# A four-layer block on one core: the last stage's key product and residual rearranged

## The chip, the cores and the metric

The kernel runs on one core of a Trainium2 chip. The metric is device microseconds (us) of one execution; the kernel before has a median of 252.87 us over 3 runs (252.08 to 253.12).

Engines are named as in the profile: PE is TensorE's matrix product and PEld its load of stationary operands, DVE is VectorE, ACT is ScalarE, POOL is GpSimd, SP is SyncE. All data is float32.

## The reference, cut to what matters

Two batches of 256 tokens with 128 channels pass four layers, each added to the running `x` with a tanh gate: cross attention, a mixture of experts, three iterations of slot attention with a GRU cell, and a channel mixing layer. The change touches the last of them and the hand-over to it:

```
x = x + tanh(g_xattn[1]) * slots_after_3_iterations(layernorm(x), ctx)
y = layernorm(x);  y_prev = y shifted by one token, zero in front (per batch)
xr = mu_r*y + (1-mu_r)*y_prev
xk = mu_k*y + (1-mu_k)*y_prev
r  = sigmoid(xr @ W_r.T)
k  = square(relu(xk @ W_k.T))
x  = x + tanh(g_ffn[1]) * r * (k @ W_v.T)
```

`mu_r` and `mu_k` are one number per channel.

## The kernel before, in words

The kernel is written per engine: each engine has its own instruction list, in the order in which it is written, and semaphores (`wait_ge`, `then_inc`) tie the lists together. No planner reorders anything. The stages follow one another; inside a stage the two batches (b = 0, 1) are interleaved by hand.

**Slot iterations.** Each iteration runs on PE (`pe_updates`), ACT (`act_slots`), DVE (`dve_slots`) and POOL (one power of two numbers a partition, line 537). Iteration 0 and the last are written out, the middle one is a hardware loop. An iteration of one batch ends on DVE with `reset` and `kept`, then `renew`: `part` needs ACT's tanh `ncan`, and `sT`, the slots with channels on partitions, needs `part`. Batch 0 leads: in the last iteration DVE's order is renew(0), reset(1), kept(1), renew(1). ACT closes an iteration with `candidate(1)` and opens the next one with `square(1)` (line 672), which needs batch 1's new `sT`.

**Hand-over.** PE turns each batch's `sT` back to tokens on partitions (line 1776, semaphore `t3`) and then runs `spin`, products of constants into a bank that nobody reads. DVE, after both renewals, runs for each batch `residual` (x3 from the turned slots, the gate and x2, line 1040; it ends with a wait for its own completion) and `moments` (mean and variance). POOL takes the power of minus one half, DVE normalises (`ln3`, line 874), PE turns `ln3` to channels on partitions (line 1480) and ACT copies it into `xpad` (line 840), a buffer with one zero column in front of each batch's 256 token columns: `cur` is the slice from column 1, `prev` the slice from column 0.

**Last stage.** DVE computes for each batch xd = cur - prev (line 1291), xk = mu_k*xd + prev and xr = mu_r*xd + prev (line 1294). PE takes, for each batch, the key product of `xk` (line 1785, 256 token columns) and then the receptance product of `xr` (line 1788, two of 128 columns), and after both batches the value products (line 1793). A float32 product appears in the trace as two passes. ACT takes for each batch relu `kr`, square `ka` and tanh `rt`, in this order. DVE multiplies (`ra`, line 1300) and adds x3 (`fin`, line 1303); SP stores each batch when its `fin` is there.

Of the kernel before, what the change touches and what calls it, by code (L numbers as in the profile page):

```python
# [8 lines left out]
ACT = mybir.ActivationFunctionType  # L9
# [4 lines left out]
D = 128  # L14
# [60 lines left out]
def flamingo_kernel(nc, x_in, ctx_in, vec_in, wkq_in, wv_in, rope_in, wo_in, small_in, bo_in, downb_in,  # L75
                    wexp_in, bexp_in, out):
    stack = ExitStack()
    with stack:
# [41 lines left out]

        zve, zr, znm = cve[:, 0:2 * TT], crs[:, 0:2 * TT], cve[:, 2 * TT:3 * TT]
# [114 lines left out]
        xk = sb("xk", T)  # L236
# [9 lines left out]
        def bank(name, n=1):  # L246
# [16 lines left out]
        c_st, c_ve, c_sq, c_pw, c_n, c_tr, c_T, c_h, c_l, pn_s = (sem(n) for n in (  # L263
            "c_st", "c_ve", "c_sq", "c_pw", "c_n", "c_tr", "c_T", "c_h", "c_l", "pn_s"))
        ln_st, ln_ve, ln_pw, ln_n, ln_tr, x_T, x_h, x_l, xb_s, sin_s = (sem(n) for n in (
            "ln_st", "ln_ve", "ln_pw", "ln_n", "ln_tr", "x_T", "x_h", "x_l", "xb_s", "sin_s"))
        z_ve, z_pw, z_nm, sn_n, sn_tr, s0_n, s0_tr = (sem(n) for n in (
            "z_ve", "z_pw", "z_nm", "sn_n", "sn_tr", "s0_n", "s0_tr"))
# [15 lines left out]
        sh_ps, sht_s, shg_s, shu_s, sha_s, sho_s = (sem(n) for n in (  # L284
            "sh_ps", "sht_s", "shg_s", "shu_s", "sha_s", "sho_s"))
# [6 lines left out]
        oa_s, oa_tr, x2_s = (sem(n) for n in ("oa_s", "oa_tr", "x2_s"))  # L292


        def sems(name):
# [6 lines left out]
        t3, x3_s, xp0_s, xp_s, xd_s, xr_s, xk_s, r_ps, k_ps3, ka_s, v_ps3, \  # L302
            rt_s, ra_s, fin_s, out_s = (sem(n) for n in (
                "t3", "x3_s", "xp0_s", "xp_s", "xd_s", "xr_s", "xk_s",
# [135 lines left out]
        def _(pool):  # L440
# [73 lines left out]
            for f in range(2):  # L514
                pool.wait_ge(sht_s, f + 1)
                if f:
                    pool.wait_ge(sho_s, f)
                pool.tensor_scalar(out=sh_a[:, :], in0=sh_t[:, :], scalar1=0.5, scalar2=0.5, op0=ALU.mult,
                                   op1=ALU.add).then_inc(sha_s, 1)
                pool.wait_ge(sha_s, 3 * f + 1)  # L520
                pool.wait_ge(shg_s, f + 1)
                pool.tensor_tensor(out=sh_a[:, :], in0=sh_a[:, :], in1=sh_g[:, :], op=ALU.mult).then_inc(sha_s, 1)
                pool.wait_ge(sha_s, 3 * f + 2)
                pool.wait_ge(shu_s, f + 1)
                pool.tensor_tensor(out=sT_sh[:, f * T:(f + 1) * T], in0=sh_a[:, :], in1=sh_u[:, :],
                                   op=ALU.mult).then_inc(sha_s, 1)
                pool.wait_ge(sha_s, 3 * f + 3)
                pool.engine_nop().then_inc(sho_s, 1)
# [12 lines left out]
            rstd(LN_L + 1)  # L541

        @block.scalar
        def _(act):
# [57 lines left out]
            for dst, done in ((lT, x_T), (l_hi, x_h)):  # L602
                nc.scalar.activation(dst[:, :], bT[:, :], ACT.Identity, bias=vec[:, V_LATB:V_LATB + 1],
                                     scale=vec[:, V_LATG:V_LATG + 1]).then_inc(done, 1)
# [237 lines left out]
            for b in range(B):  # L842
                act.wait_ge(k_ps3, b + 1)
                nc.scalar.activation(kr[:, of(b)], rB[b][:, 0:S], ACT.Relu).then_inc(ka_s, 1)
                act.wait_ge(ka_s, 2 * b + 1)
                nc.scalar.activation(ka[:, of(b)], kr[:, of(b)], ACT.Square).then_inc(ka_s, 1)
                act.wait_ge(r_ps, b + 1)
                nc.scalar.activation(rt[:, of(b)], zB[b][:, 0:S], ACT.Tanh, scale=0.5).then_inc(rt_s, 1)

        @block.vector  # L850
        def _(dve):
# [20 lines left out]
            def normalise(dst, src, mvt, rs, lo, hi, s, off=0):  # L872
# [16 lines left out]
                .then_inc(c_sq, 1)  # L889
            dve.wait_ge(c_sq, 1)  # L890
# [3 lines left out]
            def ctx_low(b):  # L894
                dve.wait_ge(c_h, b + 1)
                cols = slice(b * M, (b + 1) * M)
                v.tensor_tensor(out=c_lo[:, cols], in0=cT[:, cols], in1=c_hi[:, cols].bitcast(F32),
                                op=ALU.subtract).then_inc(c_l, 1)
# [74 lines left out]
            dve.wait_ge(x_h, 1)  # L973
# [178 lines left out]
            for b in range(B):  # L1152
                dve.wait_ge(oa_tr, b + 1)
                residual(x2, (bK, bR)[b][:, 0:S], 2, x1, b, x2_s, b + 1)
                for t in (2 * b, 2 * b + 1):
                    v.bn_stats(xst[:, t * 6:t * 6 + 6], tiles(x2)[:, t, :]).then_inc(ln_st, 1)
                if b:
                    scaled_slots(0)
                for k in range(2):
                    t = 2 * b + k  # L1160
                    dve.wait_ge(ln_st, 2 * TT + 4 * (B + b) + k + 1)
                    v.bn_aggr(xmv[:, t * 2:t * 2 + 2], xst[:, t * 6:t * 6 + 6]).then_inc(ln_st, 1)
                dve.wait_ge(ln_st, 2 * TT + 4 * (B + b) + 4)
                v.tensor_scalar(out=zve[:, 4 * b:4 * b + 2], in0=variances(xmv, 2 * b, 2 * b + 2), scalar1=LN_EPS,
                                scalar2=None, op0=ALU.add).then_inc(z_ve, 1)
                v.tensor_scalar(out=zve[:, 4 * b + 2:4 * b + 4], in0=variances(xmv, 2 * b, 2 * b + 2),
                                scalar1=1.0 + RMS_EPS, scalar2=RMS_EPS * LN_EPS, op0=ALU.mult,
                                op1=ALU.add).then_inc(z_ve, 1)

            def scaled_turned(b):  # L1170
                dve.wait_ge(sn_tr, b + 1)
                v.tensor_copy(sn[b][:, :], work1[b][:, 0:S]).then_inc(sn0_s, 1)

            def slots_turned(b):
                dve.wait_ge(s0_tr, b + 1)
                v.tensor_copy(sT[b][:, :], s0_bank[b]).then_inc(slot_dve[b], DVE_STEPS.index("sn") + 1)
# [65 lines left out]

            def dve_slots(it, first=False, last=False):
# [27 lines left out]
                if not last:  # L1271
                    rms(0, it + 1)
                renew(1, it)

            dve_slots(0, first=True)
# [5 lines left out]
            for b in range(B):  # L1281
                dve.wait_ge(t3, b + 1)
                residual(x3, (bK, bR)[b][:, 0:S], 1, x2, b, x3_s, b + 1)
                moments(x3, b, LN_L, 2)
# [3 lines left out]
            for b in range(B):  # L1288
                prev, cur = xpad[:, b * (S + 1):b * (S + 1) + S], xpad[:, b * (S + 1) + 1:(b + 1) * (S + 1)]
                dve.wait_ge(xp_s, b + 1)  # L1290
                v.tensor_tensor(out=xd[:, of(b)], in0=cur, in1=prev, op=ALU.subtract).then_inc(xd_s, 1)
                dve.wait_ge(xd_s, b + 1)
                for dst, mu, done in ((xk, V_MUK, xk_s), (xr, V_MUR, xr_s)):
                    v.scalar_tensor_tensor(out=dst[:, of(b)], in0=xd[:, of(b)], scalar=vec[:, mu:mu + 1], in1=prev,
                                           op0=ALU.mult, op1=ALU.add).then_inc(done, 1)
# [11 lines left out]
        def _(pe):  # L1307
# [371 lines left out]
            turn_slots(sn_t, 0, work1[0][:, 0:S], sn_n, sn_tr)  # L1679
            turn_slots(s0_t, 0, s0_bank[0], s0_n, s0_tr)  # L1680
# [73 lines left out]
            turn_slots(sn_t, 1, work1[1][:, 0:S], sn_n, sn_tr)  # L1754
            turn_slots(s0_t, 1, s0_bank[1], s0_n, s0_tr)
# [24 lines left out]
            for b in range(B):  # L1780
                turn_tokens(ln3, b, work1[b], 2 * TT)
            spin(work1[0][:, 512:1024], 0, 256)
            for b in range(B):
                pe.wait_ge(xk_s, b + 1)
                mm(rB[b][:, 0:S], w("wk"), xk[:, of(b)]).then_inc(k_ps3, 1)
                pe.wait_ge(xr_s, b + 1)
                for k in range(2):
                    last = mm(zB[b][:, k * D:(k + 1) * D], xr[:, b * S + k * P:b * S + (k + 1) * P], w("wr"))
                last.then_inc(r_ps, 1)
            for b in range(B):  # L1790
# [4 lines left out]
                last.then_inc(v_ps3, 1)  # L1795

# [50 lines left out]
```

## Time and profile before

| | |
|---|---|
| median of 3 runs | 252.87 us (252.08 to 253.12) |
| the profiled execution | 253.42 us, of which the span from the first to the last instruction is 251.1 us |
| mean granted clock of TensorE | 0.992 |
| PE, PEld busy | 226.6 us (90%), 170.1 us (68%) |
| DVE, ACT, POOL busy | 187.0 us (74%), 125.1 us (50%), 31.2 us (12%) |
| chain that ended last, by engine | PE 68%, DVE 15%, ACT 7%, DMA 4%, issue 3%, POOL 1% |

Each row of the timeline is one instruction, or several of one kind merged (xN): start in us from the span's start, duration in us, engine, line, operation, written tile <- read tiles, shapes, and in brackets the engine's idle time before it with what ended it. The chain is followed back from the last instruction; "issue" in it is time in which the engine waited for nothing that the profile shows.

### The profile page before, as it was taken

To read this page: it belongs to the slowest core of one execution; us is meant where nothing else is said; L and a number is where in the kernel's file an instruction comes from. 1 tells how busy PE (TensorE), PEld (TensorE's weight loads), DVE (VectorE), ACT (ScalarE), POOL (GpSimd) and SP (SyncE) were. 2 spreads that over 40 slices of the span, in tenths; PEclk is the share of its full clock that TensorE was granted. 3 is DMA by queue.
4 is the path that set the end of the run, shared out by engine and by line. 5 is a ranking of instruction groups with operands and counts; after the bars stand their busy time and mean duration, and the time that the engine had idled before them with its cause. 6 is when DMAs were issued, how large, how long until landed. Compare 5 with 4: busy or idle time off the path is not lost.

```text
span 251.1 us, 6115 instructions
## 1 busy us (share of the span) xinstructions
PE 226.6 (90%) x2342; PEld 170.1 (68%) x2342; DVE 187.0 (74%) x430; ACT 125.1 (50%) x264; POOL 31.2 (12%) x47
## 2 busy tenths in 40 slices
PE   7799899969999999999789899999779989889883
PEld 2477688858988888989423456555458869679542
DVE  2998689849898988734499987899568368456693
ACT  2578456636656676711641033343247648637613
POOL 3672300000000000001372000000030020030020
PEclk9999999997999999999999999999999999999999
DMA  6916396999723313200999935600000000000001
GB/s 173 383 42 232 130 270 160 314 299 258 228 110 127 116 62 121 87 3 0 319 315 313 303 91 166 170 0 3 0 0 3 3 0 0 3 0 0 0 0 43
DMA packets 10627, 30.43 MB, mean 121 GB/s; under 512 B 1632, under 2 KB 2416, under 8 KB 10480
## 3 DMA queue, kind: packets, MB, share of 16 engines
q1 hardware_dynamic: 10176, 29.51, 36.9%
q10 hardware_dynamic: 432, 0.67, 0.8%
q8 instruction: 12, 0.20, 0.3%
q14 instruction: 7, 0.06, 0.1%
HBM read 21.46 MB, written 0.26 MB: 86 GB/s over the span
## 4 chain that ended last, share of the span: by engine, by line
PE 68%; DVE 15%; ACT 7%; DMA 4%; issue 3%; POOL 1%; POOLq 0%; DVEq 0%; ACTq 0%
PE bS L1309 29%; PE bV L1309 17%; PE bK L1309 7%; PE bR L1309 6%; DMA vals<-v_sb 4%; PE bT L1309 4%; DVE work L1070 2%; DVE top L1068 2%; PE bT L1597 2%; PE bT L1426 1%; ACT tz L786 1%; ACT utok L772 1%; ACT s_t L751 1%; DVE ln L874 1%; DVE cn_t L874 1%
## 5 line engine op out<-in xcount | busy, mean ns | idle before, releaser
L593 ACT ACTIVATE ex<-bS 128x1024 f32<-128x1024 f32 x32 | 31.8, 1019 | 11.9 <-PE bS L1309 11.9
L1309 PE MATMUL bV<-vals,ex 128*64 128x65 f32 x960 | 32.3, 227 | 2.1 <-DMA vals<-v_sb 2.1
L1309 PEld LDWEIGHTS bV<-vals,ex 128*64 128x64 f32 x960 | 30.2, 141 | 4.6 <-DMA vals<-v_sb 2.3
L944 DVE TENSOR_SCALAR ex<-ex 128x1024 f32<-128x1024 f32 x32 | 22.2, 694 | 4.4 <-ACT ex L593 4.2
L1309 PE MATMUL bS<-q_hi,k_hi 64*128 64x256 f32 x128 | 20.1, 306 | 1.1 <-issue 0.6
L1309 PE MATMUL bS<-q_hi,k_lo 64*128 64x256 f32 x128 | 18.4, 279 | 0.0
L1309 PE MATMUL bS<-q_lo,k_hi 64*128 64x256 f32 x128 | 18.4, 278 | 0.0
L1309 PE MATMUL bS<-wexp,xinT 128*64 128x512 f32 x64 | 16.7, 605 | 0.6 <-ACT xinT L705 0.6
L1309 PEld LDWEIGHTS bS<-q_hi,k_hi 64*128 64x128 f32 x128 | 12.3, 185 | 4.6 <-issue 3.9
L571 ACT ACTIVATE k_hi<-prod 128x512 fp32r<-128x512 f32 x16 | 10.1, 629 | 10.5 <-DVE prod L917 9.3
L1309 PE MATMUL bT<-ones,ident 128*128 128x512 f32 (+1 forms) x24 | 13.5, 688 | 1.9 <-POOL ones L447 1.8
L917 DVE TENSOR_TENSOR prod<-prod,swapT 128x512 f32<-128x512 f32 x16 | 11.3, 704 | 4.4 <-DMA swapT<-prod 4.4
L764 ACT ACTIVATE e<-bS,nmx 128x256 f32<-128x256 f32 x24 | 11.1, 469 | 5.9 <-DVE nmx L1195 5.6
L619 ACT ACTIVATE oT<-bT 128x256 f32 (+1 forms) x16 | 6.1, 381 | 12.9 <-PE bT L1426 12.9
L1309 PEld LDWEIGHTS bS<-q_lo,k_hi 64*128 64x128 f32 x128 | 12.5, 186 | 0.0
L1309 PEld LDWEIGHTS bS<-q_hi,k_lo 64*128 64x128 f32 x128 | 12.5, 187 | 0.0
L1309 PE MATMUL bS<-vs,e 128*128 128x129 f32 x96 | 12.3, 276 | 0.0
L1309 PEld LDWEIGHTS bS<-vs,e 128*128 128x128 f32 x96 | 12.0, 191 | 0.3
L1309 PE MATMUL bS<-sn,k1T 128*128 128x256 f32 x48 | 11.7, 387 | 0.3 <-DVE sn L1189 0.3
L1195 DVE TENSOR_REDUCE nmx<-bS 128x2 f32<-128x512 f32 x12 | 8.2, 686 | 3.4 <-PE bS L1309 3.4
L716 ACT ACTIVATE tbuf<-gbuf 128x512 f32<-128x512 f32 x8 | 5.1, 632 | 11.5 <-DVE gbuf L1121 11.5
L1309 PEld LDWEIGHTS bT<-ones,ident 128*128 128x128 f32 x24 | 5.1, 231 | 7.7 <-issue 4.5
(317 smaller groups left out, 529.9 us busy)
## 6 DMA issues: line engine op xcount, KB each, us to landing
wexp<-in_wexp SPq DMA_DIRECT2D x16, 768.0 KB, 7.1
vals<-v_sb SPq DMA_DIRECT2D x16, 260.0 KB, 3.2
swapT<-prod SPq DMA_DIRECT2D x32, 128.0 KB, 2.1
wexp<-in_bexp SPq DMA_DIRECT2D x16, 256.0 KB, 9.6
small<-in_small SPq DMA_DIRECT2D x1, 1160.0 KB, 5.4
wkq<-in_wkq SPq DMA_DIRECT2D x1, 896.0 KB, 9.2
ctx_t<-in_ctx SPq DMA_DIRECT2D x2, 256.0 KB, 3.7
wv<-in_wv ACTq DMA_DIRECT2D x1, 512.0 KB, 7.2
```

Of the source, the lines that this page charges most:

```text
L571: nc.scalar.activation(k_hi[b][:, :], ksum[b], ACT.Copy).then_inc(k_h, 1)
L593: nc.scalar.activation(ex[b][:, d * 4 * S:(d + 1) * 4 * S], bS[d][:, :], ACT.Exp, scale=ATT_SCALE).then_inc(exp_s, 1)
L619: nc.scalar.activation(oT[:, bass.ds(p * T + b * S, S)], bT[:, 0:S], ACT.Copy).then_inc(oT_s, 1)
L716: nc.scalar.activation(tbuf[:, :], gbuf[:, :], ACT.Tanh, scale=0.5).then_inc(th_s, 1)
L764: nc.scalar.activation(e1[b][:, m * S:(m + 1) * S], work1[b][:, m * S:(m + 1) * S], ACT.Exp, scale=-1.0, bias=nmx[b][:, m:m + 1], accum_ou ...
L874: v.tensor_scalar(out=tiles(dst)[:, t, :], in0=tiles(src)[:, t, :], scalar1=mean(mvt, t), scalar2=rs[:, off + t:off + t + 1], op0=ALU.subt ...
L917: v.tensor_tensor(out=ksum[b], in0=ksum[b], in1=swapT[b][:, :], op=ALU.add).then_inc(k_sum, 1)
L944: v.tensor_scalar(out=part, in0=part, scalar1=EXP_HI, scalar2=EXP_LO, op0=ALU.min, op1=ALU.max).then_inc(clip_s, 1)
L1068: v.max(out=top8[:, :], in_=src[:, :]).then_inc(pick_s, 1)
L1070: v.match_replace(out=work[:, :], in_to_replace=top8[:, :], in_values=src[:, :], imm_value=-1.0)\
L1195: v.tensor_reduce(out=nmx[b][:, 2 * h:2 * h + 2], in_=work1[b][:, h * 512:(h + 1) * 512].rearrange("p (m k) -> p m k", k=S), axis=AX.X, op ...
L1309: return nc.tensor.matmul(o, a, b, start=start, stop=stop)
```

## The change

1. In the last iteration DVE runs batch 0's residual between kept(1) and renew(1). After the iteration it runs moments(0), residual(1), moments(1).
2. DVE computes 1 - mu_k once (`mu_prev`, one instruction ahead of iteration 0). ACT, between iteration 0 and the loop, writes two scaled copies of the key weights: `wk_cur` = mu_k * W_k and `wk_prev` = (1 - mu_k) * W_k, both with one row per input channel (128x128).
3. `xk` is gone: PE's key product is two products that add up in one bank, `wk_cur` with `cur` and `wk_prev` with `prev`, straight from `xpad`.
4. `xd` is computed on POOL, after its two powers of the last layer norm; DVE keeps `xr`.
5. PE's order in the last stage: both key products, receptance(0), values(0), receptance(1), values(1). The `spin` ahead of the last stage (256 columns) is gone.
6. ACT's order: relu and square of both batches, then both tanh.
7. Some semaphores are merged (each waiter waits for the same instructions as before), and POOL's `engine_nop` in the shared expert is gone.

```
...
+        mu_prev = cve[:, 3 * TT:3 * TT + 1]
...
@@ gpsimd
             rstd(LN_L)
             rstd(LN_L + 1)
+            for b in range(B):
+                prev, cur = xpad[:, b * (S + 1):b * (S + 1) + S], xpad[:, b * (S + 1) + 1:(b + 1) * (S + 1)]
+                pool.wait_ge(xp_s, b + 1)
+                pool.tensor_tensor(out=xd[:, of(b)], in0=cur, in1=prev, op=ALU.subtract).then_inc(xd_s, 1)
@@ scalar
             act_slots(0, first=True)
+
+            act.wait_ge(mu_s, 1)
+            for dst, share_ in ((wk_cur, vec[:, V_MUK:V_MUK + 1]), (wk_prev, mu_prev)):
+                nc.scalar.activation(dst[:, :], w("wk"), ACT.Copy, scale=share_).then_inc(wk_s, 1)
             with act.Fori(1, ITERS - 1) as it:
...
                 nc.scalar.activation(ka[:, of(b)], kr[:, of(b)], ACT.Square).then_inc(ka_s, 1)
+            for b in range(B):
                 act.wait_ge(r_ps, b + 1)
                 nc.scalar.activation(rt[:, of(b)], zB[b][:, 0:S], ACT.Tanh, scale=0.5).then_inc(rt_s, 1)
@@ vector
+            def last_residual(b):
+                dve.wait_ge(t3, b + 1)
+                residual(x3, (bK, bR)[b][:, 0:S], 1, x2, b, x1_s, 2 * B + b + 1)
...
                 kept(1, it)
-                if not last:
+                if last:
+                    last_residual(0)
+                else:
                     rms(0, it + 1)
                 renew(1, it)
 
+            v.tensor_scalar(out=mu_prev, in0=vec[:, V_MUK:V_MUK + 1], scalar1=-1.0, scalar2=1.0, op0=ALU.mult,
+                            op1=ALU.add).then_inc(mu_s, 1)
             dve_slots(0, first=True)
...
-            for b in range(B):
-                dve.wait_ge(t3, b + 1)
-                residual(x3, (bK, bR)[b][:, 0:S], 1, x2, b, x3_s, b + 1)
-                moments(x3, b, LN_L, 2)
+            moments(x3, 0, LN_L, 2)
+            last_residual(1)
+            moments(x3, 1, LN_L, 2)
             for b in range(B):
                 normal(ln3, x3, b, LN_L)
 
-            for b in range(B):
-                prev, cur = xpad[:, b * (S + 1):b * (S + 1) + S], xpad[:, b * (S + 1) + 1:(b + 1) * (S + 1)]
-                dve.wait_ge(xp_s, b + 1)
-                v.tensor_tensor(out=xd[:, of(b)], in0=cur, in1=prev, op=ALU.subtract).then_inc(xd_s, 1)
+            def mixed(b):
                 dve.wait_ge(xd_s, b + 1)
-                for dst, mu, done in ((xk, V_MUK, xk_s), (xr, V_MUR, xr_s)):
-                    v.scalar_tensor_tensor(out=dst[:, of(b)], in0=xd[:, of(b)], scalar=vec[:, mu:mu + 1], in1=prev,
-                                           op0=ALU.mult, op1=ALU.add).then_inc(done, 1)
+                v.scalar_tensor_tensor(out=xr[:, of(b)], in0=xd[:, of(b)], scalar=vec[:, V_MUR:V_MUR + 1],
+                                       in1=xpad[:, b * (S + 1):b * (S + 1) + S], op0=ALU.mult,
+                                       op1=ALU.add).then_inc(xr_s, 1)
+
+            mixed(0)
+            mixed(1)
@@ tensor
-            for b in range(B):
-                turn_tokens(ln3, b, work1[b], 2 * TT)
-            spin(work1[0][:, 512:1024], 0, 256)
-            for b in range(B):
-                pe.wait_ge(xk_s, b + 1)
-                mm(rB[b][:, 0:S], w("wk"), xk[:, of(b)]).then_inc(k_ps3, 1)
+            def mixed_keys(b):
+                prev, cur = xpad[:, b * (S + 1):b * (S + 1) + S], xpad[:, b * (S + 1) + 1:(b + 1) * (S + 1)]
+                pe.wait_ge(wk_s, 2)
+                pe.wait_ge(xp_s, b + 1)
+                mm(rB[b][:, 0:S], wk_cur[:, :], cur, True, False)
+                mm(rB[b][:, 0:S], wk_prev[:, :], prev, False, True).then_inc(k_ps3, 1)
...
+            turn_tokens(ln3, 0, work1[0], 2 * TT)
+            turn_tokens(ln3, 1, work1[1], 2 * TT)
+            mixed_keys(0)
+            mixed_keys(1)
+            receptance(0)
+            last_values(0)
+            receptance(1)
+            last_values(1)
```

`receptance(b)` and `last_values(b)` hold the products of lines 1786 to 1789 and 1791 to 1795 unchanged.

## Rows read from the trace of the kernel before

**Rows 1.** Timeline, end of the last slot iteration: start, duration, engine, line, operation, [idle].
```profile
237.27 0.42 DVE L1231 SCALAR_TENSOR_TENSOR keep<-tz,half 128x256 f32<-128x256 f32 x1
237.39 0.51 ACT L791 ACTIVATE ncan<-npre,vec 128x256 f32<-128x256 f32 x1 [0.56 <-DVE npre L1225]
...
237.93 0.42 DVE L1237 SCALAR_TENSOR_TENSOR part<-tz,ncan 128x256 f32<-128x256 f32 x1 [0.24 <-ACT ncan L791]
238.39 0.43 DVE L1240 SCALAR_TENSOR_TENSOR sT<-part,keep 128x256 f32<-128x256 f32 x1
238.73 0.48 DVE L1040 SCALAR_TENSOR_TENSOR x<-bK,tg,x_t 128x256 f32<-128x256 f32 x1
...
239.24 0.49 DVE L857 BATCH_NORM_STATS2 xst<-x 128x6 f32<-128x128 f32 x2
```

**Rows 2.** Timeline, from the second turned batch to the padded tokens.
```profile
238.87 0.44 PE L1776 MATMUL bR<-ident,sT 128*128 128x128 f32 x2 [0.67 <-DVE sT L1240]
...
239.14 2.31 PE L1309 MATMUL bS<-ones,ident 128*128 128x512 f32 x6
...
241.78 0.58 PE L1480 MATMUL bS<-ident,ln 128*128 128x128 f32 x2 [0.32 <-DVE ln L874]
...
242.46 0.39 ACT L840 ACTIVATE xpad<-bS 128x256 f32<-128x256 f32 x1 [4.56 <-PE bS L1480]
...
243.13 0.60 PE L1309 MATMUL bS<-ones,ident 128*128 128x256 f32 x2
243.33 0.39 ACT L840 ACTIVATE xpad<-bS 128x256 f32<-128x256 f32 x1 [0.49 <-PE bS L1480]
```

**Rows 3.** Timeline of the last stage's products and of the gated result.
```profile
243.88 0.70 PE L1309 MATMUL bK<-xk,small 128*128 128x256 f32 x2
...
244.41 0.61 PE L1309 MATMUL bR<-small,xr 128*128 128x128 f32 x4
...
244.62 0.39 ACT L844 ACTIVATE kr<-bK 128x256 f32<-128x256 f32 x1 [0.90 <-PE bK L1309]
...
245.03 0.42 ACT L846 ACTIVATE ka<-kr 128x256 f32<-128x256 f32 x1
...
245.35 0.37 ACT L848 ACTIVATE rt<-bR 128x256 f32<-128x256 f32 x1
...
246.84 0.42 DVE L1300 SCALAR_TENSOR_TENSOR ra<-rt,bS 128x256 f32<-128x256 f32 x1 [1.36 <-PE bS L1309]
247.29 0.48 DVE L1303 SCALAR_TENSOR_TENSOR fin<-ra,tgh,x 128x256 f32<-128x256 f32 x1
...
247.93 0.42 DVE L1300 SCALAR_TENSOR_TENSOR ra<-rt,bS 128x256 f32<-128x256 f32 x1 [0.15 <-issue]
248.39 0.48 DVE L1303 SCALAR_TENSOR_TENSOR fin<-ra,tgh,x 128x256 f32<-128x256 f32 x1
```

**Rows 4.** Chain that ended last (start, length, what), one group of the last iteration.
```profile
229.32 0.86 PE bV L1309 x4
```

**Rows 5.** Timeline of POOL and DVE around 23 us, and a page group.
```profile
23.41 0.74 POOL L489 TENSOR_TENSOR w_lo<-wkq,w_hi 128x256 fp32r<-128x256 f32 x1 [5.49 <-ACT w_hi L581]
...
23.68 1.01 DVE L917 TENSOR_TENSOR prod<-prod,swapT 128x512 f32<-128x512 f32 x1
...
L917 DVE TENSOR_TENSOR prod<-prod,swapT 128x512 f32<-128x512 f32 x16 | 11.3, 704 | 4.4 <-DMA swapT<-prod 4.4
```

**Rows 6.** Timeline of ACT at the first loop's start, and its groups by shape.
```profile
203.45 0.51 ACT L791 ACTIVATE ncan<-npre,vec 128x256 f32<-128x256 f32 x1 [0.25 <-DVE npre L1225]
...
204.91 0.42 ACT L672 ACTIVATE sq<-sT 128x256 f32<-128x256 f32 x1 [0.95 <-DVE sT L1240]
...
L751 ACT ACTIVATE s_t<-x_t,cve,crs 128x128 f32<-128x128 f32 x4 | 1.8, 485 | 2.6 <-DVE cve L1149 2.6
```

**Rows 7.** Granted clock in 40 slices, and PE's timeline at 55 us.
```profile
PEclk9999999997999999999999999999999999999999
...
55.02 3.11 PE L1309 MATMUL bV<-vals,ex 128*64 128x65 f32 x64 [2.08 <-DMA vals<-v_sb]
```

More of the change, by code:

```diff
@@ L235, in flamingo_kernel @@
         xr = sb("xr", T)
-        xk = sb("xk", T)
+        wk_cur = sb("wk_cur", D)
+        wk_prev = sb("wk_prev", D)
         kr = sb("kr", T)
@@ L261, in flamingo_kernel @@
         PAR_TGH, PAR_WSC, _, PAR_HSUM, PAR_HB, PAR_IOTA = range(1, 7)
[L263 to L268, printed above, removed]
+        c_st, c_ve, c_pw, c_n, c_tr, c_h, c_l, pn_s = (sem(n) for n in (
+            "c_st", "c_ve", "c_pw", "c_n", "c_tr", "c_h", "c_l", "pn_s"))
+        ln_st, ln_ve, ln_pw, ln_n, ln_tr, x_h, x_l, xb_s, sin_s = (sem(n) for n in (
+            "ln_st", "ln_ve", "ln_pw", "ln_n", "ln_tr", "x_h", "x_l", "xb_s", "sin_s"))
+        z_ve, z_pw, z_nm, sn_n, s0_n, z_tr = (sem(n) for n in ("z_ve", "z_pw", "z_nm", "sn_n", "s0_n", "z_tr"))
         wv_h, wv_l, w_h, w_l, v_ps, v_a, v_d = (sem(n) for n in ("wv_h", "wv_l", "w_h", "w_l", "v_ps", "v_a", "v_d"))
@@ L282, in flamingo_kernel @@
             "pick_s", "sl_s", "ch_s", "sl_tr", "slT_s", "oh_s", "idr_s", "g_ps", "xin_s"))
-        sh_ps, sht_s, shg_s, shu_s, sha_s, sho_s = (sem(n) for n in (
-            "sh_ps", "sht_s", "shg_s", "shu_s", "sha_s", "sho_s"))
+        sh_ps, sht_s, shg_s, shu_s, sha_s = (sem(n) for n in (
+            "sh_ps", "sht_s", "shg_s", "shu_s", "sha_s"))
         pn_tr, pnT_s, wqk_ps, wqk_s, k1_ps, k1_s, v1_ps, v1_s = (sem(n) for n in (
@@ L291, in flamingo_kernel @@
                              "re_s", "rs_s", "one_s", "eo_ps", "eo_s", "eol_s", "sct_ps"))
-        oa_s, oa_tr, x2_s = (sem(n) for n in ("oa_s", "oa_tr", "x2_s"))
+        oa_s, oa_tr = sem("oa_s"), sem("oa_tr")
         def sems(name):
@@ L300, in flamingo_kernel @@
         sn0_s, hn0_s = sem("sn0_s"), sem("hn0_s")
-        t3, x3_s, xp0_s, xp_s, xd_s, xr_s, xk_s, r_ps, k_ps3, ka_s, v_ps3, \
+        t3, xp0_s, xp_s, xd_s, xr_s, mu_s, wk_s, r_ps, k_ps3, ka_s, v_ps3, \
             rt_s, ra_s, fin_s, out_s = (sem(n) for n in (
-                "t3", "x3_s", "xp0_s", "xp_s", "xd_s", "xr_s", "xk_s",
+                "t3", "xp0_s", "xp_s", "xd_s", "xr_s", "mu_s", "wk_s",
                 "r_ps", "k_ps3", "ka_s", "v_ps3", "rt_s", "ra_s", "fin_s", "out_s"))
@@ L516, in _ @@
                 if f:
-                    pool.wait_ge(sho_s, f)
+                    pool.wait_ge(sha_s, 3 * f)
                 pool.tensor_scalar(out=sh_a[:, :], in0=sh_t[:, :], scalar1=0.5, scalar2=0.5, op0=ALU.mult,
@@ L526, in _ @@
                                    op=ALU.mult).then_inc(sha_s, 1)
-                pool.wait_ge(sha_s, 3 * f + 3)
-                pool.engine_nop().then_inc(sho_s, 1)
             for b in range(B):
@@ L557, in ctx_out @@
                 act.wait_ge(c_tr, b + 1)
-                for dst, done in ((cT, c_T), (c_hi, c_h)):
+                for dst in (cT, c_hi):
                     nc.scalar.activation(dst[:, b * M:(b + 1) * M], (bK, bV)[b][:, :], ACT.Identity,
                                          bias=vec[:, V_CTXB:V_CTXB + 1],
-                                         scale=vec[:, V_CTXG:V_CTXG + 1]).then_inc(done, 1)
+                                         scale=vec[:, V_CTXG:V_CTXG + 1]).then_inc(c_h, 1)
             ctx_out(0)
@@ L601, in _ @@
             act.wait_ge(ln_tr, 1)
-            for dst, done in ((lT, x_T), (l_hi, x_h)):
+            for dst in (lT, l_hi):
                 nc.scalar.activation(dst[:, :], bT[:, :], ACT.Identity, bias=vec[:, V_LATB:V_LATB + 1],
-                                     scale=vec[:, V_LATG:V_LATG + 1]).then_inc(done, 1)
+                                     scale=vec[:, V_LATG:V_LATG + 1]).then_inc(x_h, 1)
             for i in (8, 9):
@@ L888, in _ @@
             v.tensor_tensor(out=cve[:, CT:2 * CT], in0=means(mv, 0, CT), in1=means(mv, 0, CT), op=ALU.mult)\
-                .then_inc(c_sq, 1)
-            dve.wait_ge(c_sq, 1)
+                .then_inc(c_st, 1)
+            dve.wait_ge(c_st, 2 * CT + 1)
             v.scalar_tensor_tensor(out=cve[:, CT:2 * CT], in0=cve[:, CT:2 * CT], scalar=RMS_EPS,
@@ L894, in ctx_low @@
             def ctx_low(b):
-                dve.wait_ge(c_h, b + 1)
+                dve.wait_ge(c_h, 2 * b + 2)
                 cols = slice(b * M, (b + 1) * M)
@@ L972, in _ @@
             v_copy(7)
-            dve.wait_ge(x_h, 1)
+            dve.wait_ge(x_h, 2)
             v.tensor_tensor(out=l_lo[:, :], in0=lT[:, :], in1=l_hi[:, :].bitcast(F32), op=ALU.subtract).then_inc(x_l, 1)
@@ L1153, in _ @@
                 dve.wait_ge(oa_tr, b + 1)
-                residual(x2, (bK, bR)[b][:, 0:S], 2, x1, b, x2_s, b + 1)
+                residual(x2, (bK, bR)[b][:, 0:S], 2, x1, b, x1_s, B + b + 1)
                 for t in (2 * b, 2 * b + 1):
@@ L1170, in scaled_turned @@
             def scaled_turned(b):
-                dve.wait_ge(sn_tr, b + 1)
+                dve.wait_ge(z_tr, 2 * b + 1)
                 v.tensor_copy(sn[b][:, :], work1[b][:, 0:S]).then_inc(sn0_s, 1)
             def slots_turned(b):
-                dve.wait_ge(s0_tr, b + 1)
+                dve.wait_ge(z_tr, 2 * b + 2)
                 v.tensor_copy(sT[b][:, :], s0_bank[b]).then_inc(slot_dve[b], DVE_STEPS.index("sn") + 1)
@@ L1666, in _, with turn_slots @@
                 last.then_inc(oa_tr, 1)
-            def turn_slots(src, b, dst, ready, turned):
+            def turn_slots(src, b, dst, ready):
                 for k in range(2):
@@ L1673, in turn_slots @@
                     last = nc.tensor.transpose(dst[:, k * P:(k + 1) * P], tiles(src)[:, 2 * b + k, :], ident[:, :])
-                last.then_inc(turned, 1)
+                last.then_inc(z_tr, 1)
             slot_values(0)
@@ L1678, in _ @@
             spin(uB, 0, 256)
-            turn_slots(sn_t, 0, work1[0][:, 0:S], sn_n, sn_tr)
-            turn_slots(s0_t, 0, s0_bank[0], s0_n, s0_tr)
+            turn_slots(sn_t, 0, work1[0][:, 0:S], sn_n)
+            turn_slots(s0_t, 0, s0_bank[0], s0_n)
             def mean_square(b, it):
@@ L1753, in _ @@
             slot_scores(0, 1, 0)
-            turn_slots(sn_t, 1, work1[1][:, 0:S], sn_n, sn_tr)
-            turn_slots(s0_t, 1, s0_bank[1], s0_n, s0_tr)
+            turn_slots(sn_t, 1, work1[1][:, 0:S], sn_n)
+            turn_slots(s0_t, 1, s0_bank[1], s0_n)
             hidden(0, 0)
@@ L1779, in _, with receptance @@
                 spin(work1[0][:, 512:1024], 1 + b, 256)
-            for b in range(B):
-                turn_tokens(ln3, b, work1[b], 2 * TT)
-            spin(work1[0][:, 512:1024], 0, 256)
-            for b in range(B):
-                pe.wait_ge(xk_s, b + 1)
-                mm(rB[b][:, 0:S], w("wk"), xk[:, of(b)]).then_inc(k_ps3, 1)
+            def mixed_keys(b):
[4 more added lines that the diff above has]
+                mm(rB[b][:, 0:S], wk_prev[:, :], prev, False, True).then_inc(k_ps3, 1)
+            def receptance(b):
                 pe.wait_ge(xr_s, b + 1)
@@ L1789, in _, with last_values @@
                 last.then_inc(r_ps, 1)
-            for b in range(B):
+            def last_values(b):
                 pe.wait_ge(ka_s, 2 * b + 2)
```

## The prediction

> **What bounds the kernel now.** I read the chain that ended last first: from the first slot iteration on it is almost wholly PE, DVE and ACT handing one tile to the next, with PE's groups of passes the longest pieces [rows 4]. No engine is full at the end; what counts is how early each hand-over comes. So the timeline from the last renewal to the last addition is the view that decides, and in it who waits for whom.
>
> Three places are to be seen there. First, DVE has nothing to do between kept(1), begun at 237.27, and part(1) at 237.93, which waits for ACT's tanh `ncan`; batch 0's residual, whose turned slots have long been there, begins only at 238.73, behind both renewals [rows 1]. Second, PE has turned both batches and spins at 243.13, and starts the first key product only at 243.88: between `xpad` (242.46 + 0.39 = 242.85) and it lie two DVE instructions, xd and xk [rows 2, 3]. Third, the end is DVE's: ra and fin of batch 0, a hole, ra and fin of batch 1 [rows 3].
>
> **The sum.** I carry the change along this timeline, part by part; the profiled execution took 253.42 us, 251.1 of it the span and 2.32 around it.
>
> *Residual between the renewals.* An independent instruction of this shape starts 0.34 behind the one ahead (238.39 to 238.73), and one that waits for the residual's end starts 0.51 behind it (238.73 to 239.24) [rows 1]. So residual(0) starts at 237.27 + 0.34 = 237.61, and part(1) at 237.61 + 0.51 = 238.12 in place of 237.93: 0.19 later, as `ncan` is ready at 237.90 and no longer the last. Queued behind the residual are part(1) and sT(1), and for these wait PE's turn of batch 1 and all behind it. sT(1) starts at 238.12 + 0.46 = 238.58. Next on DVE are now the moments of batch 0, with nothing to wait for: 238.58 + 0.34 = 238.92, against 239.24. Gain 0.32. From here to `ln3` DVE has the same instructions in the same distances. PE's turn of batch 1 moves from 238.87 to 239.06 and is done at 239.50, ahead of residual(1). The spin behind it ends at 241.45 + 0.19 = 241.64; the first turn of `ln3` would start at 241.78 - 0.32 = 241.46, so its first tile may come up to 0.18 late; the second needs the second normalisation anyway and is not held up. I take 0 for it, at most 0.18.
>
> *Key product straight from `xpad`.* All moved by 0.32: xpad(0) ends at 242.53, xpad(1) runs from 243.01 to 243.40, and PE is free of the turns at 243.13 - 0.32 = 242.81, where the spin began [rows 2]. mixed_keys(0) starts there. It has four passes of 256 columns where there were two. Four such passes take 0.86 of the chain [rows 4], two took 0.70 from start to end [rows 3], so four end 0.70 + 0.43 = 1.13 after their start: 243.94. ACT's relu was 0.04 behind the product (243.88 + 0.70 = 244.58, relu at 244.62 [rows 3]): it starts at 243.98, not 244.62. That is 0.64 earlier: 0.32 from above, 0.75 from xd, xk and the spin, less 0.43 for two more passes. mixed_keys(1) follows without a gap at 243.67 (xpad(1) is there since 243.40) and ends at 244.80.
>
> *Order of PE and ACT.* A group of four passes of 128 columns is half of 0.86, so 0.43 apart, and ends 0.61 after its start [rows 3]. receptance(0) 244.53 to 245.14, values(0) 244.96 to 245.57, receptance(1) 245.39 to 246.00, values(1) 245.82 to 246.43. ACT: kr(0) 243.98; square 0.41 behind it, 244.39 to 244.81, in time for values(0); kr(1) at 244.84, its square 245.25 to 245.67, in time for values(1); the next starts 0.32 behind a square (245.03 to 245.35): rt(0) 245.57 to 245.94, rt(1) 246.04 to 246.41. So the tanh of batch 0 is late next: it has to let batch 1's relu and square pass. ra(0) starts at 245.99, with 0.05 for the hand-over, against 246.84: 0.85 earlier. From there I keep the distances of before: fin(0) +0.45, ra(1) +0.64, fin(1) +0.46, so the last fin at 247.54 for 248.39, and the stores behind it as before.
>
> *xd on POOL.* The trace has no such subtraction at the end. Nearest is the same shape at 23.41: 0.74 [rows 5]. Beside it DVE's product of two tiles took 1.01 where its kind takes 0.704, 0.3 more, so the two engines do hold each other up. My upper end is 0.74 plus a whole DVE instruction of 0.48, 1.22, and the lower 0.74, as the same shape can hardly take less; what DVE is spared by it is in the sum above already. At 0.74: xd(0) 242.6 to 243.35, xr(0) done at 243.9, wanted at 244.53; xd(1) 243.5 to 244.24, xr(1) done at 244.8, wanted at 245.39. At 1.22: xr(0) at 244.4, still in time; xr(1) at 245.6, 0.2 late, which moves values(1) to 246.63 and is still ahead of ra(1) at 247.08. I take 0; the cover is PE's second key product, and without it each 0.1 late is 0.1 of receptance.
>
> The Trainium skill ("SBUF — State Buffer", SBUF: two separate sides) says that GpSimd and a VectorE instruction with two SBUF inputs hold one pair of ports in turn, whole instructions long. By it xd(1) would stand behind xr(0), or the other way round; the 0.3 of [rows 5] agrees. It is why the late subtraction below has a chance of its own.
>
> *Scaled weights.* Two ACT instructions of 128x128 stand ahead of the loop, where ACT is idle for 0.95 between `ncan` (203.96) and the square of batch 1 at 204.91 [rows 6]. The nearest row reads SBUF, scales by a column and takes 0.485: two end at 203.96 + 0.97 = 204.93, just as the square is due. Cost 0 to 0.02, if the loop's entry hides in the same idle time as before. If that entry itself filled the 0.95, the square would be up to 0.97 late, and one for one so would the end, as PE takes its mean of batch 1 ahead of the next scores. I take 0, from the row's own duration. DVE's one-column mu_prev stands behind batch 1's normalisation and ahead of a maximum that waits for scores: 0, at most the 0.42 that DVE's full-width instructions take [rows 1]. The merged semaphores and the dropped nop take no work from the chain: 0 either way.
>
> Sum: 251.1 - 0.85 = 250.25 of span, 252.57 with 2.32 around it. The median lies 0.55 under the profiled execution, so 252.0. The chain's price and gain: +0.19, -0.51, -0.75, +0.43, and -0.21 from the end's order.
>
> **Rivals.** *The hole closes too.* ra(1) starts 0.16 behind the end of fin(0) and 0.64 behind its start, with no work named that it waits for [rows 3]. If that was values(1) coming late, its products are now done 0.65 ahead of ra(1), and ra(1) may follow at 0.34: 0.30 more, 251.7. For it: both its inputs are early. Against: the modelled end of the product was ahead of it before, too.
>
> *The loop's start.* The scaled copies hold up batch 1's square as worked out above, half of 0.97 in the middle: 252.0 + 0.5 = 252.5. For: 204.93 against 204.91 leaves no reserve. Against: scaled instructions in a row overlap.
>
> *Late subtraction.* POOL, held up by DVE and slow to answer, delays receptance(1) so that values(1) ends behind 247.0. It decides from 1.4 a subtraction, and beyond that each 0.1 costs 0.2; at 1.7 it takes 0.6: 252.6. Against: twice the shape's row.
>
> *Slower: the clock.* The spin ahead of the last stage is gone and the turn of batch 1 comes 0.19 later, so PE's longest gap at the end grows from 0.67 to 0.86 [rows 2]. At 55 us PE stood idle for 2.08 and the clock fell, 7 tenths in that slice [rows 7]. It decides if the clock is at its lower level (1.2 GHz, half) when the key products start: their 3.5 us of passes (2 x 0.86 + 4 x 0.43) would take twice that, of which some 3.0 reach ra(1): 255.0. Against: a gap of 0.86 is far from 2.08, and the gaps of 0.67 left 9 in every slice at the end.
>
> **Chances.** Forecast 252.0, 0.58; hole closed 251.7, 0.18; loop's start 252.5, 0.12; late subtraction 252.6, 0.08; clock 255.0, 0.04. The runs of before spread over 1.04 us, and about 0.5%, 1.26 us, can be told from no change: faster means under 251.61. The first two cases reach that only with some luck in the spread and with the hole closed: 0.20 in all. Slower, above 254.13, is the clock alone: 0.04. Same: 0.76. Range: from 251.4 (the hole closed and 0.3 of spread) to 252.9 (the loop's start at its end), leaving out the clock and tails.
>
> **What would show it.** Residual(0) between kept and part, part(1) 0.19 later, the moments 0.3 earlier; the first key product starting as the turns end, with relu 0.6 earlier; DVE's xr done before PE asks, seen in PE waiting for nothing between the key products and values(1); ra(0) released by ACT's tanh; ACT's first square of batch 1 still released by DVE's sT. The prediction is wrong if the square is released by ACT's own copies, if PE waits for xr, if the granted clock falls in the last slices, or if the hole ahead of ra(1) changes.

## The result and the profile after

The changed kernel takes 251.63 us (median of 21 runs, 250.45 to 252.67), the kernel before in runs beside them 252.70 (21 runs, 250.96 to 253.87): a ratio of 0.996, 95% interval 0.9942 to 0.9978. That is 0.4%, or 1.0 us, faster: clear of the noise, and under the 0.5% that I had set for "faster". The forecast median was 252.0. The profiled execution took 252.53 us with a span of 250.2; the prediction's sum had 252.57 and 250.25.

The timeline of the changed kernel from the last kept(1) to the padded tokens answers to [rows 1, 2] (start, duration, engine, line, operation, idle before it):

```profile
237.40 0.42 DVE L1239 SCALAR_TENSOR_TENSOR keep<-tz,half 128x256 f32<-128x256 f32 x1
237.52 0.51 ACT L794 ACTIVATE ncan<-npre,vec 128x256 f32<-128x256 f32 x1 [0.56 <-DVE npre L1233]
237.74 0.48 DVE L1048 SCALAR_TENSOR_TENSOR x<-bK,tg,x_t 128x256 f32<-128x256 f32 x1
...
238.25 0.42 DVE L1245 SCALAR_TENSOR_TENSOR part<-tz,ncan 128x256 f32<-128x256 f32 x1
238.71 0.42 DVE L1248 SCALAR_TENSOR_TENSOR sT<-part,keep 128x256 f32<-128x256 f32 x1
239.05 0.48 DVE L865 BATCH_NORM_STATS2 xst<-x 128x6 f32<-128x128 f32 x2
...
239.19 0.44 PE L1791 MATMUL bR<-ident,sT 128*128 128x128 f32 x2 [0.85 <-DVE sT L1248]
...
241.62 0.55 PE L1495 MATMUL bS<-ident,ln 128*128 128x128 f32 x2
...
242.26 0.39 ACT L847 ACTIVATE xpad<-bS 128x256 f32<-128x256 f32 x1 [4.23 <-PE bS L1495]
...
242.52 0.58 PE L1495 MATMUL bS<-ident,ln 128*128 128x128 f32 x2 [0.35 <-DVE ln L882]
```

The residual x fills DVE's wait for ncan; part follows it with no idle time noted. It starts 0.03 behind the residual's end (237.74 + 0.48 = 238.22) and 0.22 behind ncan's.

The timeline of the last stage answers to [rows 3]:

```profile
242.73 0.61 POOL L544 TENSOR_TENSOR xd<-xpad 128x256 f32<-128x256 f32 x1 [0.65 <-ACT xpad L847]
...
242.93 0.61 PE L1324 MATMUL bK<-xpad,wk_cur 128*128 128x256 f32 x2
...
243.37 0.48 DVE L1305 SCALAR_TENSOR_TENSOR xr<-xd,vec,xpad 128x256 f32<-128x256 f32 x1 [0.66 <-POOL xd L544]
243.38 0.59 PE L1324 MATMUL bK<-xpad,wk_prev 128*128 128x256 f32 x2
243.60 0.73 POOL L544 TENSOR_TENSOR xd<-xpad 128x256 f32<-128x256 f32 x1 [0.26 <-ACT xpad L847]
...
243.81 0.59 PE L1324 MATMUL bV<-xpad,wk_cur 128*128 128x256 f32 x2
244.01 0.38 ACT L851 ACTIVATE kr<-bK 128x256 f32<-128x256 f32 x1 [0.49 <-PE bK L1324]
...
244.67 0.61 PE L1324 MATMUL bR<-small,xr 128*128 128x128 f32 x4
244.87 0.38 ACT L851 ACTIVATE kr<-bV 128x256 f32<-128x256 f32 x1
...
245.29 0.42 ACT L853 ACTIVATE ka<-kr 128x256 f32<-128x256 f32 x1
...
245.61 0.36 ACT L856 ACTIVATE rt<-bR 128x256 f32<-128x256 f32 x1
...
246.01 0.42 DVE L1315 SCALAR_TENSOR_TENSOR ra<-rt,bS 128x256 f32<-128x256 f32 x1 [1.16 <-ACT rt L856]
...
246.47 0.48 DVE L1318 SCALAR_TENSOR_TENSOR fin<-ra,tgh,x 128x256 f32<-128x256 f32 x1
246.87 0.41 DVE L1315 SCALAR_TENSOR_TENSOR ra<-rt,bS 128x256 f32<-128x256 f32 x1
...
247.31 0.49 DVE L1318 SCALAR_TENSOR_TENSOR fin<-ra,tgh,x 128x256 f32<-128x256 f32 x1
```

PE's passes now stand in a row from the turn of batch 1's `ln3` (242.52) on, and ra(0) is released by ACT's tanh.

As executions differ ahead of the last iteration (below), I compare distances. The *tail* runs from the start of kept(1) in the last iteration to the start of the last fin: 248.39 - 237.27 = 11.12 before [rows 1, 3], 247.31 - 237.40 = 9.91 after. It is 1.21 shorter; the span is only 0.9 shorter, because kept(1) began 0.13 later and the way from the last fin to the end took 2.89 in place of 2.71.

ACT's timeline where the loop begins answers to [rows 6]:

```profile
203.59 0.51 ACT L794 ACTIVATE ncan<-npre,vec 128x256 f32<-128x256 f32 x1 [0.26 <-DVE npre L1233]
...
204.00 0.39 ACT L839 ACTIVATE wk_cur<-small,vec 128x128 f32<-128x128 f32 x1
...
204.29 0.39 ACT L839 ACTIVATE wk_prev<-small,cve 128x128 f32<-128x128 f32 x1
...
205.04 0.42 ACT L675 ACTIVATE sq<-sT 128x256 f32<-128x256 f32 x1 [0.36 <-DVE sT L1248]
```

The two copies fill part of the 0.95 that stood there before; the square still waits for DVE's sT.

### The profile page after: what moved, and what is told of

Its sections match the earlier page's. It is cut to its first block, busy times and chain, and to the rows that moved or that the text cites. A ratio compares the mean times of both kernels' runs of the same rounds, so it can differ in the third digit from the quotient of the medians.

```text
span 250.2 us, 6121 instructions
## 1 busy us (share of the span) xinstructions
PE 226.0 (90%) x2344; PEld 170.7 (68%) x2344; DVE 185.1 (74%) x427; ACT 125.8 (50%) x266; POOL 32.3 (13%) x49
## 4 chain that ended last, share of the span: by engine, by line
PE 69%; DVE 14%; ACT 8%; DMA 4%; issue 2%; POOL 1%; DVEq 0%; POOLq 0%; ACTq 0%
PE bS L1324 29%; PE bV L1324 17%; PE bK L1324 8%; PE bR L1324 6%; DMA vals<-v_sb 4%; PE bT L1324 4%; DVE work L1078 2%; DVE top L1076 2%; PE bT L1612 2%; PE bT L1441 1%; ACT tz L789 1%; ACT utok L775 1%; ACT s_t L754 1%; DVE cn_t L882 1%; DVE xst L865 1%
```

## The experiments

The measures of all runs are distances from start to start in one profiled execution each: ra(0), the gap from fin(0) to ra(1), and the tail, all in us and the first and last counted from the last kept(1). Where a kernel was profiled twice, they agree within 0.01. Of most of these kernels there is one time only, inside the spread of the runs above, so the times are not used.

| kernel | ra(0) | fin(0) to ra(1) | tail |
|---|---|---|---|
| before | 9.57 | 0.64 | 11.12 |
| before, profiled again | 9.57 | 0.64 | 11.12 |
| after | 8.61 | 0.40 | 9.91 |
| after, profiled again | 8.60 | 0.40 | 9.91 |
| residual alone | 9.24 | 0.40 | 10.55 |
| residual back | 8.94 | 0.40 | 10.25 |
| xd on DVE (twice) | 8.61, 8.61 | 0.62, 0.63 | 10.14, 10.14 |
| old order | 9.09 | 0.40 | 10.40 |
| six copies | 8.60 | 0.40 | 9.91 |
| values late, 128 / 256 columns | 8.61 / 8.61 | 0.49 / 0.70 | 10.01 / 10.22 |
| spin kept | 9.04 | 0.41 | 10.34 |
| square on DVE | 8.43 | 0.44 | 9.78 |

My theory is the prediction's chain: each part is worth what it moves on the way kept, residual, layer norm, turns, PE's passes, ra. The rivals stand with each run.

Three of the rows are steps from the kernel before to the changed one: 11.12, with the residual 10.55 (0.24 of this step is the gap), with the key products, xd on POOL and the spin gone 10.40 ("old order"), with the new order 9.91. So this second step without the new order is worth 0.15 of the tail; the new order without it was not run.

**The residual, alone and taken back.** In the kernel before:

```
                 kept(1, it)
-                if not last:
+                if last:
+                    last_residual(0)
+                else:
                     rms(0, it + 1)
                 renew(1, it)
...
+            moments(x3, 0, LN_L, 2)
+            last_residual(1)
+            moments(x3, 1, LN_L, 2)
```

> The kernel before with batch 0's residual between the renewals and nothing else of the change. Measure: the tail, from the start of kept(1) of the last iteration to the start of the last fin; 11.12 us before, 9.91 after. Theory (the residual is worth 0.32: part(1) 0.19 later, moments 0.51 nearer): tail 10.80, and 0.64 from fin(0) to ra(1) as in the kernel before. Rival (POOL's power or PE's spin takes the gain back): tail 11.0 to 11.12.

ra(0) came 0.33 earlier, as in theory, but the tail is 10.55 and not 10.80: the gap from fin(0) to ra(1) had shrunk too, by 0.24, which neither theory nor rival had.

In the changed kernel, the reverse:

```
-                if last:
-                    last_residual(0)
-                else:
+                if not last:
                     rms(0, it + 1)
...
+            last_residual(0)
             moments(x3, 0, LN_L, 2)
```

> The changed kernel with batch 0's residual behind the renewals again. Theory (parts add up): tail 9.91 + 0.32 = 10.23. Rival (PE's key products start when PE is free of the turns and lose nothing by a later layer norm): tail about 9.91.

Tail 10.25: the residual is worth 0.34 there too. The rival is out.

**xd back on DVE.**

```
-                pool.tensor_tensor(out=xd[:, of(b)], in0=cur, in1=prev, op=ALU.subtract).then_inc(xd_s, 1)
...
             def mixed(b):
+                dve.wait_ge(xp_s, b + 1)
+                v.tensor_tensor(out=xd[:, of(b)], in0=cur, in1=prev, op=ALU.subtract).then_inc(xd_s, 1)
```

> The changed kernel with both subtractions xd back on DVE. Theory (POOL's subtraction is hidden behind PE's key products): tail 9.91, within 0.03, though xr is ready some 0.2 us earlier. Rival (POOL's subtraction sets receptance): tail 9.7 to 9.8.

ra(0) and fin(0) did not move (8.61, 9.06): POOL's subtraction is hidden, and the rival is out. But the theory's tail of 9.91 missed: it is 10.14, as the gap ahead of ra(1) was back with 0.62. In this kernel xd on POOL is thus worth 0.23, for a reason that the theory does not hold.

**The orders of before.**

```
             mixed_keys(0)
-            mixed_keys(1)
             receptance(0)
+            mixed_keys(1)
+            receptance(1)
             last_values(0)
-            receptance(1)
             last_values(1)
...
-            for b in range(B):
                 act.wait_ge(r_ps, b + 1)
                 nc.scalar.activation(rt[:, of(b)], zB[b][:, 0:S], ACT.Tanh, scale=0.5).then_inc(rt_s, 1)
```

> The changed kernel with the orders of before in the last stage: PE key, receptance of batch 0, then of batch 1, then both value products; ACT relu, square, tanh of batch 0, then of batch 1. Theory (the order is worth what lets values(0) and ra(0) start before batch 1 is through): ra(0) at 8.9 behind kept(1) in place of 8.61, tail 10.2. Rival (PE's sum of passes is the bound in any order): tail 9.91.

Tail 10.40: the order is worth 0.49, more than the theory's 0.29. The timeline of this kernel has the 0.2:

```profile
242.66 0.48 DVE L1304 SCALAR_TENSOR_TENSOR xr<-xd,vec,xpad 128x256 f32<-128x256 f32 x1 [0.65 <-POOL xd L544]
242.67 0.59 PE L1323 MATMUL bK<-xpad,wk_prev 128*128 128x256 f32 x2
...
243.20 0.71 PE L1323 MATMUL bR<-small,xr 128*128 128x128 f32 x4
...
243.75 0.60 PE L1323 MATMUL bV<-xpad,wk_cur 128*128 128x256 f32 x2
...
245.78 0.42 DVE L1314 SCALAR_TENSOR_TENSOR ra<-rt,bS 128x256 f32<-128x256 f32 x1 [1.65 <-PE bS L1323]
```

The receptance follows the key product by 0.53 and the next key product follows that by 0.55, where passes without a wait stand 0.43 to 0.45 apart. Here xr(0) comes too late: it ends at 243.14, and the receptance starts 0.06 behind it. In the changed order the second key product covers it.

**Four more copies in the loop's idle time.**

```
+            for k in range(4):
+                nc.scalar.activation(more[:, k * D:(k + 1) * D], w("wk"), ACT.Copy, scale=mu_prev).then_inc(wk_s, 1)
```

> The changed kernel with four more scaled copies of the key weights (into a tile that nobody reads) behind the two, ahead of ACT's loop. Measure: from the start of ncan of batch 1 in iteration 0 to the start of kept(1) in the last iteration, 33.82 us before and 33.81 after. Theory (the two copies cost nothing only because ACT is idle there; 0.36 of idle time is left ahead of the square): four copies 0.29 apart take 1.16, the square starts 0.8 later, and the distance grows one for one to 34.6. Rival (the square is not on the path): 33.8.

The distance grew to 34.41, by 0.60; the theory had 34.6. ACT's and PE's timeline of this kernel:

```profile
202.01 0.51 ACT L795 ACTIVATE ncan<-npre,vec 128x256 f32<-128x256 f32 x1 [0.25 <-DVE npre L1236]
...
203.01 1.26 ACT L842 ACTIVATE more<-small,cve 128x128 f32<-128x128 f32 x4
204.18 0.40 ACT L676 ACTIVATE sq<-sT 128x256 f32<-128x256 f32 x1
...
204.63 0.60 PE L1327 MATMUL bS<-mean_col,sq 128*128 128x1 f32 x4 [0.33 <-ACT sq L676]
```

The square has no idle time ahead of it any more: it starts 2.17 behind ncan, where it was 1.46 before [rows 6], 0.71 later; PE then waits for it. Some 0.1 of the delay is absorbed ahead of PE's wait. So the place is on the path, and the change's two copies are free only because they end in time.

**Values(1) held back.** A product of constants ahead of it (shown with 128 columns; the other has 256):

```
             receptance(1)
+            spin(bK[:, S:2 * S], 0, 128)
             last_values(1)
```

> The changed kernel with a product of constants of 128 columns (two passes, 0.21 us), which nobody reads, ahead of values(1). It tells what the hole between fin(0) and ra(1) was: 0.64 from start to start before, 0.40 after. Theory A (ra(1) starts 0.11 behind the release by values(1), or 0.40 behind fin(0), whichever is later; the 0.64 had another cause): 0.53, tail 10.04. Theory B (a wait that is not met yet when DVE gets to it costs 0.40 behind its release, as the chain of the kernel before shows): 0.82, tail 10.33.

> As the one before with 256 columns (two passes, 0.43 us) ahead of values(1). Theory A: 0.75 from fin(0) to ra(1), tail 10.26. Theory B: 1.04, tail 10.55; if only a release during fin(0) costs it, 0.75 here and 0.82 with 128 columns.

0.49 and 0.70: 0.21 apart for 0.21 of passes, and within 0.05 of theory A. ra(1) follows values(1) closely when these are last. The chain of the second kernel (start, length, what) has 0.10 between them:

```profile
245.79 0.46 PE bS L1324 x4
246.24 0.03 issue
246.27 0.02 DVEq L1313
246.29 0.05 issue
246.34 0.43 DVE ra L1315
```

So a late values(1) can't have made the 0.64 of the kernel before by the wait alone; theory B is out.

**The spin kept ahead of the key products.**

```
+            spin(bS[0][:, 512:1024], 0, 256)
             mixed_keys(0)
```

> The changed kernel with the 256 columns of spin kept ahead of the key products. Theory (PE is the bound from the turns to values(1)): two passes, 0.43, stand ahead of all, tail 10.34. Rival (ACT's relu, square and tanh are the bound and leave PE some slack): tail 9.91 to 10.2. The granted clock stays at 9 tenths or more in the last slices with it and without it.

Tail 10.34, 0.43 longer: PE has no slack from the turns on. The granted clock (tenths, 40 slices) was at the top in every slice with the spin; in the changed kernel without it the last slices were at the top too:

```profile
PEclk9999999999999999999999999999999999999999
```

**The hole ahead of ra(1), once more.** Kernels unchanged, profiled again:

> The kernel before, profiled once more, with nothing changed. It tells whether the hole of 0.64 from fin(0) to ra(1) belongs to the kernel or to the one execution. Theory A (to the instruction stream or its waits): 0.64 again, tail 11.12. Theory B (to the execution): 0.40, tail 10.88.

> The changed kernel with xd on DVE, profiled once more: it had 0.62 from fin(0) to ra(1) and a tail of 10.14. Theory A (the hole belongs to the kernel): 0.62 and 10.14 again. Theory B (to the execution): 0.40 and 9.92.

> The changed kernel, profiled once more. Theory A: 0.40 from fin(0) to ra(1), tail 9.91 again. Theory B: 0.40 or 0.64, tail 9.91 or 10.15; all distances ahead of fin(0) as in the first profile within 0.02.

All three came out as in theory A: the gap belongs to the kernel. The chains of the kernel with xd on DVE and of the one with the residual alone, side by side at the same place:

```profile
245.77 0.22 DVE fin L1317
245.99 0.40 issue
246.39 0.43 DVE ra L1314
```

```profile
245.53 0.23 DVE fin L1308
245.76 0.17 issue
245.93 0.42 DVE ra L1305
```

In both the last release comes 0.22 or 0.23 behind the start of fin(0), and ra(1) starts 0.40 or 0.17 behind it. Neither the waits nor their moment tell the two apart, and the order of DVE's instructions from the subtractions on is the kernel before's in the second one. What makes this gap is open: the runs show in which kernels it stands, and no more. It is 0.24 of the tail's 1.21.

**A step further.** ACT's queue (relu, square of batch 1) held back the tanh of batch 0; here the square of batch 1 is on DVE:

```
-                nc.scalar.activation(ka[:, of(b)], kr[:, of(b)], ACT.Square).then_inc(ka_s, 1)
+            dve.wait_ge(ka_s, 3)
+            v.tensor_tensor(out=ka[:, of(1)], in0=kr[:, of(1)], in1=kr[:, of(1)], op=ALU.mult).then_inc(kd_s, 1)
```

(ACT keeps the square of batch 0.)

> The changed kernel with the square of batch 1's relu on DVE, so that ACT comes to the tanh of batch 0 earlier. Theory (PE's passes are the bound now, ACT's queue only delays ra(0)): ra(0) 8.45 behind kept(1) in place of 8.61, ra(1) waits for values(1), tail 9.85 without a hole. Rival (ACT's queue is the bound): tail 9.75. Against the kernel before in time: 1.1 to 1.2 us in the tail, ratio 0.995 to 0.996.

Tail 9.78, and a median of 251.10 us in 7 runs: 0.9942 of the kernel before, 95% interval 0.991 to 0.9973. In the tail it beats both kernels; in time the interval holds the changed kernel's ratio of 0.996, so that it is faster than that one is not shown. The tail is nearer the rival's 9.75 than the theory's 9.85; the timeline decides between them:

```profile
245.84 0.42 DVE L1319 SCALAR_TENSOR_TENSOR ra<-rt,bS 128x256 f32<-128x256 f32 x1
246.01 0.61 PE L1328 MATMUL bS<-small,ka 128*128 128x128 f32 x4
...
246.30 0.48 DVE L1322 SCALAR_TENSOR_TENSOR fin<-ra,tgh,x 128x256 f32<-128x256 f32 x1
246.74 0.42 DVE L1319 SCALAR_TENSOR_TENSOR ra<-rt,bS 128x256 f32<-128x256 f32 x1
```

values(1) ends at 246.62 and ra(1) starts 0.12 behind it, 0.44 behind fin(0), where 0.40 is the pitch without a wait: the theory's reason holds, by 0.04, and its 9.85 was 0.07 too high. Now PE's passes set both ra(0) and ra(1).

## Why the prediction came out

The sum was near (250.25 against 250.2 of span), but that is luck in part: the tail lost 1.21, not 0.85, and 0.31 went elsewhere in that execution (0.13 ahead of the tail, 0.18 behind it). Profiled again, the same kernel had a span of 249.5. The medians fell by 1.07 (252.70 to 251.63) where the forecast had 0.87 (252.87 to 252.0), which lands next to the rival's 251.7. Of the 0.36 that the tail lost beyond the sum, 0.24 is the gap ahead of ra(1), 0.11 comes by ra(0), most of it from shorter passes. Step by step:

- *Residual between the renewals*: right. part(1) starts 0.51 behind the residual, the moments 1.65 behind kept(1) in place of 1.97, 0.32 earlier. The two experiments give 0.33 and 0.34.
- *PE's spin against the first turn of `ln3`*: right. The turn came with no idle time noted, 4.22 behind kept(1) in place of 4.51: 0.29, so 0.03 late. The second tile lost nothing by it (xpad(0) 4.86 behind kept(1), 5.19 before).
- *Key product from `xpad`*: the start was right (5.53 behind kept(1), forecast 5.54), the end was mis-sized. I took four passes as 1.13 from start to end; they took 1.04 (242.93 to 243.38 + 0.59). The 0.70 of two passes that I added to is that of a product which had waited for its operand [rows 3]; where passes already stand ahead of it, two take 0.59 to 0.61. relu came 0.10 earlier by it than forecast, and ra(0) 0.11.
- *Order of PE and ACT*: right in kind: the tanh of batch 0 is what ra(0) waits for. But the sum gave 0.32 to the key products (0.75 less 0.43) and 0.21 to the order, and the runs split it otherwise. From "residual alone" to "old order" relu(0) moved from 7.02 to 6.61 behind kept(1), 0.41 as expected with the shorter passes, yet the tail only by 0.15; the order is worth 0.49, of which 0.2 comes from PE's wait for xr(0), which the old order has beside the longer key product.
- *Distances from ra(0) on*: the step that failed, and a change of this gap is one of the prediction's own signs of being wrong. I kept 0.64 from fin(0) to ra(1); it became 0.40, and the last distance 0.44 for 0.46. The rival "the hole closes too" came true in the tail, its reason did not: the gap also stood in the kernel with xd on DVE, where values(1) was as early as in the changed one, and closed in the kernel with the residual alone, where nothing about values(1) had changed.
- *xd on POOL*: right that its lateness costs nothing. It took 0.61 and 0.73 for 0.74 forecast, so 0.74 was no lower end; xr(0) ended at 243.85, 0.82 ahead of the receptance. xd(1), which began while DVE's xr(0) was at work, took 0.12 longer than xd(0), which did not; that cost nothing. The Trainium skill ("SBUF — State Buffer", SBUF: two separate sides) says that a GpSimd instruction that reads SBUF and a VectorE one with two SBUF inputs share one pair of ports, which whichever starts first holds for its whole length while the other is blocked. The trace agrees in that xd(1) was slower beside xr(0), but not in the length: xr(0) ran on for 0.25 after xd(1) had begun, and xd(1) lost 0.12. That the sum has nothing for the 0.23 by which the tail is longer with xd on DVE belongs to the failed step above.
- *Scaled weights*: right, 0. They took 0.39 each and 0.29 apart, less than the 0.485 I used, and the square was released by DVE's sT with 0.36 to spare. Their cover is now priced: 0.60 for four copies more.
- *The clock rival* fell: PE's gap ahead of the turn of batch 1 grew to 0.85, as forecast, and the last slices stayed at 9.

The distance from the loop's start to the last kept(1) was 33.81 for 33.82, and from the start of DVE's first `top` (at 124.62 before, 124.76 after), ahead of POOL's part in the shared expert, 112.64 for 112.65. So `mu_prev`, the copies and the dropped `engine_nop` cost and gave nothing there.

## What to carry to other kernels

Work the handover chain from the last tile backwards and carry each start along it; a residual moved into a neighbour's wait was worth what the rows' distances said, to 0.02 us. Folding a mix of operands into scaled weights takes serial elementwise steps out from between two products; here it brought relu 0.41 earlier, but only 0.15 of that reached the end until the order was changed with it, so look again at who waits behind the folded product. Take the time of a product from a row in the same position (behind a wait, or behind other passes), and before calling a change free, add more of it to see how much cover is left. A distance that is carried over unexplained, as the 0.64 here, is a term like any other and can move.

## What the runs showed of the hardware beside that

The spread of the runs is as large as the effect. In the profiles it arises ahead of 125 us, far from the change: from DVE's first `top` to the last kept(1) all of them took 112.62 to 112.66, but for the one with six copies. Most of it stands where PE waits for the transfers of `vals`. In four profiles (kernel before twice, after, square on DVE) PE did not wait at 48 us and then waited 1.99 to 2.28 at 53 to 55 us; the granted clock stood at 0.50, its lower level of 1.2 GHz, from 56 to 58 us, and the 64 products behind the wait took 3.1 to 3.6. In the other ten the waiting was split, 0.76 to 1.44 ahead of the products at 49 us and 0.72 to 1.45 ahead of those at 55 us; the clock stayed at its upper level and each 64 products took 2.1. So PE waited about as long there in all (1.75 to 2.53), but not in one piece. The changed kernel profiled again:

```profile
49.26 2.09 PE L1324 MATMUL bV<-vals,ex 128*64 128x65 f32 x64 [1.07 <-DMA vals<-v_sb]
...
55.46 2.08 PE L1324 MATMUL bV<-vals,ex 128*64 128x65 f32 x64 [1.39 <-DMA vals<-v_sb]
```

Windows of the kernel before and of the changed kernel, each profiled again (busy time and count of PE, PEld, DVE, ACT, POOL, then granted clock, DMA share, GB/s):

```profile
56.00:58.00 2.00, 2.00 (x39) 1.88 (x35) 2.00 (x5) 1.52 (x3) 0.00 (x0) 0.50 1.05 430
```

```profile
56.00:58.00 2.00, 1.57 (x55) 1.44 (x50) 1.80 (x4) 0.98 (x3) 0.00 (x0) 1.00 1.04 426
```

The last kept(1) began at 237.1 to 237.4 in the four and at 235.8 to 236.7 in the ten. Two executions of the changed kernel, one of each kind, had it 0.68 apart (237.40 and 236.72), and this change is worth 1.0 to 1.2, so it was to be read from distances inside the stage. The way from the last fin's start to the end of the span varied too, from 2.71 to 3.48.
